# A three-layer cross network: tiles of 9 rows of X by 13 rows of H in place of 6 by 20, and one accumulator for both layers

### Which function is being tuned?

```python
for gw, gb, cw, cb in layers:                                     # three layers
    H = jnp.einsum('bhd,de->bhe', X0, gw) + gb                    # (512, 39, 64)
    Xn = jnp.einsum('bhd,bmd,ohm->bod', H, X, cw) + cb[None, :, None]
    pools.append(Xn.sum(axis=-1))
    X = Xn
return jnp.concatenate(pools, axis=-1) @ fcW.T + fcb
```

### What does the change do?

The 39 rows of H go in three groups of 13 (VGROUPS), and a tile holds 9 rows of X for each of them, so that four tiles (TILES) and again three extra rows cover X. A unit is one group of H with its four tiles; a step has 6 units in place of 8, and GpSimd takes 3, 3 and 4 of the tiles of side 1. The row of ones of layer two, formerly a 40th row of H, stands in 9 further rows of its first unit. The reps are loaded whole, with their extra tile by itself. Both layers use one accumulator, which ScalarE evicts after each (x1_sb, t_sb); the other banks are three pairs for spreads and one bank for the quarters of H, which are made one at a time. h2full has two buffers, prod has three. In step one the product that makes c2 (make_vt) stands between the contractions, and the constants of the end are computed at the start. The diff, cut to what matters:

```diff
-U, V = 6, 20
-TILES, VGROUPS = 6, 2
+U, TILES, VGROUPS = 9, 4, 3
...
+KB = (K + U, K, K)
 KX = (EXTRA * F, EXTRA * H3)
...
-GROUP = 3
-UNITS = 8
-POOL_TILES = (3, 2)
-BUFS = 4
-LAST = (3, 7)
+UNITS = 2 * VGROUPS
+POOL_TILES = (3, 3, 4)
+BUFS = 3
...
-        w3_bank, vt_banks = accs[1], (accs[1], accs[0], hbanks[1], hbanks[0], accs[1])
-        q_bank, y_bank = ps[:, 0, :], ps[:, 1, :]
+        pairs = [[ps[:, 2 * r + side, :] for side in range(2)] for r in range(3)]
+        ring = [pairs[r] for r in (0, 1, 2, 1, 0, 2)]
+        xring = [pairs[r] for r in (0, 1)]
+        acc, hbank = ps[:, 6, :], ps[:, 7, :]
+        w3_bank, q_bank, vt_banks, y_bank = acc, hbank, pairs[2], pairs[0][0]
...
+            def load_x0(m):
+                src = x0h[bass.ds(m * U, U), :].unsqueeze(0).to_broadcast([V, U, TILES * 2 * N])
+                sp.dma_start(x0rep[0:K, 0:TILES, :].rearrange("p i n -> p (i n)"), src).then_inc(rep_in[0], 16)
+            def load_x0_extra(m):
+                src = x0e[bass.ds(m * EXTRA, EXTRA), :].unsqueeze(0).to_broadcast([F, EXTRA, 2 * N])
+                sp.dma_start(x0rep[0:KX[0], TILES, :], src).then_inc(extra_in[0], 16)
+            def load_h2():
                 by_u = h2_dram[0:U * TILES, :].rearrange("(u i) n -> u (i n)", u=U)
-                src = by_u[:, g * (GROUP * 2 * N):(g + 1) * (GROUP * 2 * N)].unsqueeze(0).to_broadcast([V, U, GROUP * 2 * N])
-                sp.dma_start(rep[:, g * GROUP:(g + 1) * GROUP, :].rearrange("p i n -> p (i n)"), src).then_inc(landed, 16)
-                if g == 1:
-                    src = h2_dram[U * TILES:F, :].unsqueeze(0).to_broadcast([H3, EXTRA, 2 * N])
-                    sp.dma_start(rep[0:KX[1], TILES, :], src).then_inc(landed, 16)
...
-                    for value in (n + 1, (n + 2) * QUARTERS, (n + 2) * 32, *units_done):
+                    for value in (n + 1, (n + 2) * QUARTERS, (n + 2) * 32, (n + 1) * 16, n * UNITS + 3, n * UNITS + 6, n * 2 + 1, n * 2 + 2):
                         sp.compute_val(value)
...
                 if step.has_next:
-                    for g in range(2):
-                        after_unit(step, 2 + g)
-                        load_x0(n + 1, g)
-                    store_h2(n + 1)
-                    for g in range(2):
-                        after_unit(step, 6 + g)
-                        load_h2(g)
+                    after_unit(step, 2)
+                    load_x0(n + 1)
+                    sp.wait_ge(extra_multiplied, n * 2 + 1)
+                    load_x0_extra(n + 1)
+                    store_h2(n + 1, 1 - step.buf)
+                    after_unit(step, 5)
+                    sp.wait_ge(extra_multiplied, n * 2 + 2)
+                    load_h2()
...
+            def quarter(q, m, buf):
+                pe.wait_ge(h_rest, m * QUARTERS + q)
+                make_h(q, hbank, m, buf)
+            def spread_v(buf, t):
+                layer, j = unit(t)
+                for side in range(2):
+                    nc.tensor.matmul(ring[t][side][0:krows(t), :], vsel[layer][j][0:KH, :], hsplit[0:KH, buf, side, layer, :],
                                      start=True, stop=True).then_inc(spread, 1)
...
             def spread_extra(buf, layer):
                 for side in range(2):
-                    nc.tensor.matmul(hbanks[side][0:KX[layer], :], xsel[layer][0:KH, :], hsplit[0:KH, buf, side, layer, :],
+                    nc.tensor.matmul(xring[layer][side][0:KX[layer], :], xsel[layer][0:KH, :], hsplit[0:KH, buf, side, layer, :],
                                      start=True, stop=True).then_inc(extra_spread, 1)
...
+            def contract(step, t, between=None):
+                layer, j = unit(t)
+                weights, k = cs[layer], krows(t)
+                if j == 0:
+                    wait(pe, evicted, step.n * EVICTS + layer)
+                pe.wait_ge(multiplied, units_to(step, t))
+                for i in range(TILES):
+                    if i == TILES - POOL_TILES[j]:
+                        pe.wait_ge(pool_multiplied, units_to(step, t))
                     for side in range(2):
-                        last = nc.tensor.matmul(acc[side * O:(side + 1) * O, :], weights[0:k, w, :], rhs[0:k, side, :],
-                                                start=(t % 4 == 0 and i == 0), stop=(t in LAST and i == GROUP))
+                        last = nc.tensor.matmul(acc[side * O:(side + 1) * O, :], weights[0:k, j * TILES + i, :], prod[0:k, t % BUFS, side, i, :],
+                                                start=(j == 0 and i == 0), stop=False)
+                    if between is not None:
+                        between(i)
+                if j == VGROUPS - 1:
+                    pe.wait_ge(extra_multiplied, step.n * 2 + layer + 1)
+                    kx = KX[layer]
+                    for side in range(2):
+                        last = nc.tensor.matmul(acc[side * O:(side + 1) * O, :], weights[0:kx, VGROUPS * TILES, :], prodx[0:kx, layer, side, :],
+                                                start=False, stop=True)
                 last.then_inc(contracted, 1)
...
+            def make_vt(c):
+                if c == 0:
+                    pe.wait_ge(cw2_in, 16)
+                wait(pe, vt_copied, c - 1)
+                cut = slice(c * N, min((c + 1) * N, F * O))
+                nc.tensor.matmul(vt_banks[c % 2][0:H3, 0:cut.stop - cut.start], w3t[:, :], cw2_sb[:, cut], start=True, stop=True).then_inc(vt_made, 1)
...
+            def run_first(step):
+                n, buf = step.n, step.buf
+                spread_v(buf, 1)
+                pe.wait_ge(const_steps, 3)
+                quarter(0, 1, 1)
+                contract(step, 0, make_vt)
+                make_vt(CHUNKS - 1)
+                contract(step, 1)
+                pe.wait_ge(vt_copied, CHUNKS)
...
             def run(step):
                 n, buf = step.n, step.buf
+                if step.first:
+                    run_first(step)
+                    return
                 for t in range(UNITS):
                     if t == 0:
-                        spread_v(buf, 0, 1)
+                        spread_v(buf, 1)
+                        spread_v(buf, 2)
                         if step.has_next:
-                            if step.first:
-                                pe.wait_ge(vt_copied, CHUNKS - 1)
-                            for q in range(2):
-                                make_h(q, hbanks[q], n + 1, 1 - buf)
+                            quarter(1, n + 1, 1 - buf)
                     if t == 2:
-                        if step.first:
-                            pe.wait_ge(sel_done, 2)
-                        spread_v(buf, 1, 0)
+                        spread_extra(buf, 0)
+                        spread_v(buf, 3)
                         if step.has_next:
-                            pe.wait_ge(h_rest, (n + 1) * QUARTERS + 2)
-                        spread_extra(buf, 0)
-                    if t == 4:
-                        spread_v(buf, 1, 1)
+                            quarter(2, n + 1, 1 - buf)
+                    if t == 3:
+                        spread_v(buf, 4)
+                        spread_v(buf, 5)
                         if step.has_next:
-                            for q in range(2, 4):
-                                make_h(q, hbanks[q - 2], n + 1, 1 - buf)
-                        if step.first:
-                            pe.wait_ge(c2_loaded, 48)
-                    if t == 6:
+                            quarter(3, n + 1, 1 - buf)
+                    if t == 5:
+                        spread_extra(buf, 1)
                         if step.has_next:
                             pe.wait_ge(h_rest, (n + 2) * QUARTERS)
-                            spread_v(1 - buf, 0, 0)
-                        else:
-                            make_q()
-                        spread_extra(buf, 1)
-                    if step.first and t == 0:
-                        pe.wait_ge(vt_copied, CHUNKS)
+                            spread_v(1 - buf, 0)
+                        if step.has_next2:
+                            quarter(0, n + 2, buf)
...
+            def copy_for_pool(step, t):
+                act.wait_ge(spread, units_to(step, t) * 2)
+                wait(act, pool_multiplied, units_to(step, t) - VGROUPS)
+                k = krows(t)
+                nc.scalar.copy(hpool[0:k, t % VGROUPS, :], ring[t][1][0:k, :]).then_inc(hpool_copied, 1)
+            def evict_x1(step):
+                n = step.n
+                act.wait_ge(contracted, units_to(step, 2))
+                wait(act, x2_made, n)
+                nc.scalar.activation(x1_sb[:, :], acc, ACT.Identity, bias=cb1).then_inc(evicted, 1)
+            def evict_t(n):
+                act.wait_ge(contracted, (n + 1) * UNITS)
+                wait(act, x2_made, n)
+                nc.scalar.activation(t_sb[:, :], acc, ACT.Identity, bias=fc1).then_inc(evicted, 1)
...
             def run(step):
```

(208 more changed lines are left out.)

235 lines of the change are left out of this document (100 added, 135 removed).

### What did one profiled run look like?

One profiled execution on the slowest core, in us unless ns is written; L12 is line 12 of the kernel. 1 busy time (PEld: TensorE's weight loads), 2 busy tenths in 40 slices (PEclk: granted clock), 3 DMA queues, 4 the chain that ended last, 5 costly groups with the idle time before them and its releaser, 6 DMA issues.

```text
span 1073.5 us, 13507 instructions
## 1 busy us (share of the span) xinstructions
PE 947.8 (88%) x4320; PEld 358.5 (33%) x4320; DVE 781.3 (73%) x977; ACT 222.2 (21%) x585; POOL 789.0 (73%) x300
## 2 busy tenths in 40 slices
PE   5967998899998889998889899889889998888986
PEld 4322333333333333333333333333333333333321
DVE  3447787787788777778777877877787797777764
ACT  2311212122212212221221222122122212212200
POOL 2647787777788877778787777977777788777763
PEclk9988999899999999999999999999999999999999
DMA  7556665666666566666666666665666666566640
GB/s 167 215 163 220 220 228 206 230 258 227 228 232 229 229 236 250 223 227 234 230 233 246 241 226 229 235 226 230 256 236 224 230 232 232 233 252 231 230 175 33
DMA packets 34961, 238.36 MB, mean 222 GB/s; under 512 B 4371, under 2 KB 5125, under 8 KB 19421
## 3 DMA queue, kind: packets, MB, share of 16 engines
q1 hardware_dynamic: 34949, 238.21, 60.4%
HBM read 232.68 MB, written 5.51 MB: 222 GB/s over the span
## 4 chain that ended last, share of the span: by engine, by line
DMA 72%; DVE 13%; issue 7%; SPq 7%; PE 1%; DVEq 0%
DMA h2rep<-h_scratch 46%; DMA h_scratch<-h2full 24%; DVE prod L517 5%; SPq L243 5%; DVE hsplit L498 4%; DVE prod L523 2%; DVE h2full L504 1%; DMA vt_scratch<-cw_vt 1%; SPq L252 1%; PE ps L347 1%; DMA sel_raw<-sel_dram 1%; SPq L224 0%; DVE const_row L549 0%; DVEq L494 0%; DVEq L513 0%
## 5 line engine op out<-in xcount | busy, mean ns | idle before, releaser
L347 PE MATMUL ps<-prod,c 120*64 120x512 f32 x3072 | 716.6, 613 | 80.3 <-DVE prod L523 68.0
L615 POOL TENSOR_TENSOR prod<-hpool,h2rep 120x1536 f32<-120x1536 f32 (+1 forms) x128 | 371.6, 2914 | 204.3 <-DMA h2rep<-h_scratch 203.3
L615 POOL TENSOR_TENSOR prod<-hpool,x0rep 120x1536 f32<-120x1536 f32 (+1 forms) x128 | 372.1, 2930 | 34.9 <-DMA x0rep<-x0e_dram 31.4
L347 PEld LDWEIGHTS ps<-prod,c 120*64 120x64 f32 x3072 | 210.5, 139 | 501.0 <-issue 365.2
L517 DVE TENSOR_TENSOR prod<-ps,h2rep 120x1536 f32<-120x1536 f32 x128 | 224.0, 1750 | 162.0 <-DMA h2rep<-h_scratch 162.0
L517 DVE TENSOR_TENSOR prod<-ps,x0rep 120x1536 f32<-120x1536 f32 x128 | 223.9, 1750 | 88.4 <-DMA x0rep<-x0e_dram 83.8
L444 ACT COPY hpool<-ps 120x512 f32<-120x512 f32 x128 | 75.1, 587 | 760.0 <-PE ps L324 740.7
L324 PE MATMUL ps<-hsplit,sel 104*120 104x512 f32 x256 | 94.4, 450 | 28.8 <-DVE h2full L504 28.8
L498 DVE TENSOR_TENSOR hsplit<-ps,hsplit 39x256 fp32r<-39x256 f32 x256 | 107.9, 422 | 5.7
L431 ACT CAST hsplit<-ps 39x256 fp32r<-39x256 f32 x256 | 93.5, 365 | 5.0 <-POOL hsplit L601 3.3
L324 PEld LDWEIGHTS ps<-hsplit,sel 104*120 104x120 f32 x256 | 37.2, 185 | 137.8 <-issue 81.0
(11 more groups left out here) (43 smaller groups left out, 176.7 us busy)
## 6 DMA issues: line engine op xcount, KB each, us to landing
x0rep<-x0h_dram SPq DMA_DIRECT2D x64, 1440.0 KB
h2rep<-h_scratch SPq DMA_DIRECT2D x64, 1440.0 KB
h2rep<-h_scratch SPq DMA_DIRECT2D x32, 480.0 KB
x0rep<-x0e_dram SPq DMA_DIRECT2D x32, 468.0 KB
x0t_sb<-x0t_dram SPq DMA_DIRECT2D x64, 156.0 KB, 15.1
h_scratch<-h2full SPq DMA_DIRECT2D x64, 78.0 KB
cw_vt<-cw_dram SPq DMA_DIRECT2D x1, 624.0 KB, 5.9
cw_sb<-cw_dram SPq DMA_DIRECT2D x1, 624.0 KB, 18.5
```

Of the source, the lines that this page charges most:

```text
L347: last = nc.tensor.matmul(acc[side * O:(side + 1) * O, :], weights[0:k, w, :], rhs[0:k, side, :], start=(t % 4 == 0 and i == 0), stop=(t i ...
L615: nc.gpsimd.tensor_tensor(out=prod[:, t % BUFS, 1, own, :], in0=hpool[:, j, :].unsqueeze(1).to_broadcast([K, tiles, N]), in1=reps[layer][: ...
```

### How long did it take before?

| | before |
|---|---|
| median of 3 runs (lowest, highest) | 1070.66 us (1065.19, 1074.13) |
| the profiled execution | 1075.35 us, span 1073.5 us |
| mean granted TensorE clock | 0.978 |
| busy: TensorE matmul | 947.8 us, 88%, 4320 instructions |
| busy: TensorE weight load (overlaps matmul) | 358.5 us, 33% |
| busy: VectorE | 781.3 us, 73%, 977 instructions |
| busy: GpSimd | 789.0 us, 73%, 300 instructions |
| busy: ScalarE | 222.2 us, 21%, 585 instructions |
| DMA | 238.36 MB, mean 222 GB/s, 60.4% of 16 engines |
| x0rep loads | 64 of 1440 KB, 32 of 468 KB |
| h2rep loads | 64 of 1440 KB, 32 of 480 KB |
| stores of H2 | 64 of 78 KB |

### What was expected?

The prediction took TensorE to set the pace, busy 947.8 of 1073.5 us. A step of 31.45 - 3.2 + 1.1 = 29.4 us, times 32, is 940 us; with about 60 for start and end, 1000 us, range 978 to 1030.

### What happened to the run time?

New time over old: 0.9291, so faster.

The changed kernel takes 994.62 us (median of 4 runs, 992.74 to 994.81) against 1070.54 us (median of 4): a ratio of 0.9291, 95% interval 0.925 to 0.9331.

The account below looks back on a forecast made before the run.

Parts of the forecast that it names:

- The waits, -3.2 us a step: In each step, TensorE's idle 1.92 us for VectorE's product and 1.25 us for H's rests nearly vanish: -3.2 us.
- The rate of the loads, 222 GB/s: For x0rep and h2rep loads: 4.8 MB a step instead of 6.7, moved at the old 222 GB/s.
- The forecast's test: Loads of 4.8 MB take some 22 us in a step, each having about half a step, so waits nearly vanish.
- Two more pairs of spreads, +1.1 us a step: On TensorE, two added pairs of spreads a step, each occupying it 0.57 us: +1.1 us.
- The shared accumulator, hidden: At each change of layer an added eviction of 0.69 us, covered by spreads and a quarter of H on TensorE.
- Start and end, 67 to 60 us: Outside the 32 steps, 67 us shrink to about 60 through a smaller first load and the woven weight product.
- The forecast's way to a slower time: Whole loads start late, waits stay, evictions lie open: step 34.0 us, total 1154 us; slower by over 1%: 0.05.

### Why the total was right, and which of its terms were not

The forecast was 1000 us, and 994.62 was measured. The main cause is the one it named: the waits for the reps' loads went, and TensorE's own work sets the step. Loading two of three tiles in the old kernel, nothing else changed, took 990.90 us against 1069.20, and TensorE's waits for VectorE's products fell from 68.0 to 1.7 us. It is the time of the DMAs that counts, bytes over rate: with the new kernel's main loads cut into two pieces, at 170 to 178 GB/s in place of 319 to 345, the waits came back and it took 1055.14 us with its few bytes and its new order; with the old bytes added at 326 GB/s it took 997.15. The loop behind it (load h2rep, multiply, store H2 behind the loads of x0rep, load again) was 31.4 us long before, and in the chain of the changed kernel it no longer appears. One premise was wrong: the forecast had TensorE set the pace of the old kernel as well, where this loop did (72% of the chain of waits is DMA); its sum held even so, as it takes off TensorE's waits for the loop.

Point by point:

- *The waits, -3.2 us a step.* About right. The forecast read one step of 31.45 us; 28 of the old kernel's steps 2 to 32 average 31.42. In the changed kernel the same 28 take 28.98 with 0.89 us of added spreads in them, so the waits gave 31.42 - 28.98 + 0.89 = 3.3 us. What it didn't look at is the next limit: with fewer bytes alone the old kernel's steps fell by only 2.1 us, as TensorE then waited 37.4 us in all, 1.2 us a step, for GpSimd. The changed kernel doesn't wait for GpSimd in these steps (its 11.1 us lie in step one and the last); which part of the change does that wasn't tried.
- *The rate of the loads, 222 GB/s.* This was the mean over the old span, idle time included. While x0rep loads the old kernel moved 262 GB/s at a DMA share of 0.62, the new one 319 at 0.76. The forecast's test, that 4.8 MB at the old rate are 22 us in a step, was too weak besides: at 178 GB/s they are 27 us, still under 29, and the waits were back, since the loop holds the work and the store as well. The share follows the number of copies that a load spreads over: 20 copies go as 10 of 16 (0.625), 13 as 13 of 16 (0.81), 7 as 7 of 16 (0.44, measured 0.40 and 0.48). So groups of 13 rows of H, by these shares, sped the loads up as well as making them smaller, which the forecast didn't see. That the number of copies sets the rate is argued from the shares and from the run with two pieces, not isolated in the old kernel. The Trainium skill, DMA: Bandwidth & Descriptors, section "Why a DMA increments its semaphore by 16 and not by 1", says that a DMA uses the largest number of engines up to 16 that divides the slowest dimension of both sides. The shares of this case agree for 20 and 7 copies, 0.62 and 0.40 to 0.48; they lie a little below for 13, 0.76 for 0.81, and above for 14, 0.92 for 0.875, with smaller loads beside it.
- *Two more pairs of spreads, +1.1 us a step.* Right in kind, too large: doubling two pairs in the changed kernel cost 0.89 us a step, 0.45 a pair. The 0.57 us a pair was the distance from one pair to the next matmul in the old kernel; why it is longer wasn't tried.
- *The shared accumulator, hidden.* Right: the eviction of 0.69 us stands beside spreads, and no wait of TensorE for it is in the trace.
- *Start and end, 67 to 60 us, with the weight product woven in.* Near in the sum, wrong in what it holds. By the same count 992.9 - 32 x 28.98 = 65.5 us were left, through two things that the forecast had not seen. The old 67 us held three long steps (39.29, 35.54 and 39.77 us), some 20 us more than three ordinary ones; their excess went with the waits (with two of three tiles loaded alone these steps took 31.17, 29.41 and 28.67 us). And step one, which was to get shorter, ended at 89.54 us in place of 74.54. The weaving cost that: with the product put ahead of the first contraction and the third unit's spread right behind it, step one ended at 74.32 us, and the kernel took 979.15. The product's results go through the bank pair in which the third unit's rows of H are spread, so that this spread came at 53.81 us in place of 34.79, while VectorE waited 17.3 and GpSimd 18.4 us, and TensorE then 4.07 us for GpSimd. The move also took the product out from behind a wait of 7.72 us for the X0 of the second step, and the 32 contractions of the first two units took 7.8 us in place of 14.2. How much each of these is worth was not separated.

So the sum hit in part by luck. The ordinary steps gained 31.42 - 28.98 = 2.44 us each, 76 us in 31 steps, where (3.2 - 1.1) x 32 = 67 were forecast; beyond that the three long steps gained some 20 us and step one lost 15, where 7 were to be gained. The forecast's way to a slower time, that the waits stay, was the right thing to fear: with loads that last about as long as the old ones (14 us, 15.7 before) they did, at 30.98 us a step.

### What carries over to other kernels?

Where a load, the work on it and the store that frees the next load form a loop, compare the loop's length with the busiest engine's own step: only the DMA time in excess of that step is worth much, and once the loop is shorter, further bytes are nearly free (the old bytes added back cost 2.5 us here). Look at the DMA share while a load runs, not at the mean: a share of 0.62 pointed here to a transfer whose shape leaves engines out. And forecast the first step by itself: the place of a product woven in there, in TensorE's order and in the banks, cost 15.5 us here, paid once.

### What did the runs show that was not expected?

A higher DMA share was not a higher rate: with X0 laid out five times the share went from 0.62 to 0.94 and the rate from 262 to 194 GB/s in windows with loads under way, and from 60.4% and 222 GB/s to 71.7% and 176 over the whole run.

TensorE's granted clock fell with its waits. In that kernel TensorE waited 9.47 us for a product of VectorE, which had waited for h2rep, and from 512 to 522 us it was granted 0.50, the lower of the two levels (1.2 of 2.4 GHz). Twelve contractions ahead of the wait and twelve behind it:

```profile
504.36 2.80 PE L347 MATMUL ps<-prod,c 120*64 120x512 f32 x12
...
516.62 5.39 PE L347 MATMUL ps<-prod,c 120*64 120x512 f32 x12 [9.47 <-DVE prod L523]
```

Over its span it was granted 0.868 and the same 4320 matmuls took 1015.0 us of busy time, against 947.8 at 0.978 before. So these waits cost more than their length. In the changed kernel, with no waits in the steps, the clock was 1.00 from 135 to 935 us; in the kernel before it was 0.98 there.
